# Gathers of 104 rows instead of 78 in a recommender kernel, issued one at a time, with indices placed by TensorE

## The chip, the cores and the metric

The kernel runs on 8 cores of one Trainium2 chip. Each core has its own engines: TensorE (PE in the profile, its weight loads PEld), VectorE (DVE), ScalarE (ACT), GpSimd (POOL) and SyncE (SP). The cores share nothing while they run; each takes 256 of the 2048 samples. The metric is the time on the device of the slowest core, in microseconds.

## The reference

A sample has 13 numeric and 26 categorical features, each made a token of 64 elements. A numeric token is the number times a weight row plus a bias row; a categorical token is a row looked up in a table of 1250 rows, one table per feature. Three attention layers with two heads follow, and one dot product over all tokens with a sigmoid:

```python
num_emb = num_features[:, :, None] * W_num[None] + b_num[None]
cat_emb = cat_tables[jnp.arange(NUM_CAT), cat_features]
x = jnp.concatenate([num_emb, cat_emb], axis=1)          # 2048 x 39 x 64, float32
for l in range(3):
    x = _interact(x, W_Q[l], W_K[l], W_V[l], W_O[l], W_Res[l])
logits = x.reshape(2048, -1) @ W_final.T + b_final
return jax.nn.sigmoid(logits.squeeze(-1))
```

`_interact` projects queries, keys and values, takes softmax(QK/sqrt(32)) over the 39 tokens of the sample, mixes the values, projects the result and adds `x @ wres.T`.

## The kernel before, in words

**Tiling.** A group holds six samples: two halves (T = 2, which sit side by side in the 64 + 64 elements of the partition axis) of three samples (J = 3). A chunk is two groups (G = 2), twelve samples. A core has 43 groups and so 22 chunks; the last has one group. A chunk's tokens are an array of 128 partitions (half, element) by 234 columns (group, feature, sample): per group 78 columns of categorical tokens (26 x 3) and 39 of numeric ones.

**How tokens come in.** The host lays out the categorical indices as 78 rows (feature, sample) by 88 columns (chunk, group, half). VectorE turns them into row numbers of all 26 tables taken as one, in five steps counted by the semaphore `idx_step` (L748 to L756); the last writes `row_sb`. `gather` (L210 to L217) issues one indirect DMA for each column: 78 table rows of 64 elements, one per partition, into `tok_cat`. A chunk needs four, 86 in all. GpSimd also makes the numeric tokens, by `multiply_numbers` (`tok_mul`) and `add_bias` (`tok_num`). `turn(c)` on TensorE waits for the four gathers and the numeric tokens and transposes them by matmuls against an identity: one for each group's 78 rows (L312), one for the numeric tokens (L315), into one PSUM bank `ps_x`. ScalarE and VectorE then take `ps_x` apart into a high and a low part (`x_hi`, `x_lo`) and into `x_diag`, whose last piece (`diag_ready[0]`) frees `ps_x` for the next turn.

**Order of the work.** Every engine's program is written out by hand over the same steps i = -3 to 25, and semaphores alone tie them together. In step i, `this` is chunk i, `ahead1` to `ahead3` the chunks after it and `past1` to `past4` those before. A step holds layer 0 of chunk i, layer 1 of i - 1, layer 2 of i - 2 and the end of i - 3 and i - 4. So PE interleaves `score(0)`, `project_keys(1)`, `project_values(0)`, `mix_values(1)`, `skip_into(0)`, `turn(i + 1)`, `score(1)` and so on. After a `score(n)` VectorE takes the maxima (`top`, L694) and subtracts them (`probs`, L701); these signal `sub_ready`, for which ScalarE's exponential (L609) waits, and after it the next `score` on PE, which writes the same bank.

**GpSimd's step.** Its program at L279 to L296 issues, in step i: the second two gathers of chunk i + 3, `multiply_numbers` and `add_bias` of i + 2, `multiply_skip` (`skip`) of i - 2, the first two gathers of chunk i + 3, and `multiply_worth` (`gain`) of i - 2. The last waits for ScalarE's `worth` and for the exponential of layer 2 and so ties GpSimd to the other engines. Before the steps it clears and masks constants, waits for `idx_step` 5, issues the four gathers of chunk 0, makes chunk 0's numeric tokens and issues two gathers of chunk 1.

**The start of the others.** PE multiplies weights (L400 for the keys, L407 and L409 for the values), turns chunk 0 when GpSimd's masks (`masks_made`) and the gathers are there, and multiplies the last weights (L419). VectorE copies the products (L767, L773, L776) and splits them into high and low parts (L782: `key_lo` and others).

Of the kernel before, what the change touches and what calls it, by code (L numbers as in the profile page):

```python
# [36 lines left out]
NUM_ROWS = J * NUM_NUM  # L37

# [12 lines left out]
def recsys_attention(nc, num, cat, tables, w_key, w_val, wres_t, w_fin, b_fin, out):  # L51
    with ExitStack() as ctx:
# [6 lines left out]
        def sem(name):  # L59
            return ctx.enter_context(nc.semaphore(name))  # L60
# [31 lines left out]
        row_sb = sb("row_sb", [CAT_ROWS, COLS], U32)  # L92
        num_in = sb("num_in", [G * NUM_ROWS, CHUNKS * T + 2 * E])
        num_sb, num_w, num_b = num_in[:, 0:CHUNKS * T], num_in[:, CHUNKS * T:CHUNKS * T + E], num_in[:, CHUNKS * T + E:]
        tok_cat = sb("tok_cat", [CAT_ROWS, CHUNKS, G, T, E])
# [49 lines left out]
        idx_step = sem("idx_step")  # L145
        mul_done = sem("mul_done")
        num_ready = sem("num_ready")

        gathered = [sem(f"gathered{k}") for k in range(2)]
# [38 lines left out]

        def even(ng):

            return ng * TOK + ng * TOK % 2

        with nc.Block() as block:
# [15 lines left out]
            def _(pool):  # L209
                def gather(c, ns):  # L210

                    for n in ns:
                        if n < groups_in(c) * T:
                            pool.indirect_dma_start(  # L214
                                out=tok_cat[:, c, n // T, n % T, :], out_offset=None, in_=tab_rows,
                                in_offset=bass.IndirectOffsetOnAxis(ap=row_sb[:, c * NT + n:c * NT + n + 1], axis=0),
                            ).then_inc(gathered[c % 2], 16)  # L217
# [40 lines left out]
                nc.gpsimd.memset(ident[:], 0.0)  # L258
                nc.gpsimd.memset(same[:], 1.0).then_inc(blank, 1)
# [7 lines left out]
                                        pattern=[[F, J]], channel_multiplier=-1)  # L267
                for x in x_diag:
# [8 lines left out]
                gather(1, range(NT // 2))  # L277

                for i in STEPS:  # L279
                    ahead3, ahead2, ahead1, this, past1, past2, past3, past4 = chunks_at(i)  # L280
                    if ahead3:

                        if ahead3 >= 2:
                            pool.wait_ge(x_turned, ahead3 - 1)
                        gather(ahead3, range(NT // 2, NT))
                    if ahead2:
                        multiply_numbers(ahead2)
                        add_bias(ahead2)
                    if past2 is not None:
                        multiply_skip(past2)  # L290
                    if ahead3 is not None and ahead3 >= 2:

                        pool.wait_ge(x_turned, ahead3 - 1)
                        gather(ahead3, range(NT // 2))
                    if past2 is not None:
                        multiply_worth(past2)  # L296

                for k in range(2):
                    pool.wait_ge(gathered[k], 16 * T * sum(groups_in(c) for c in range(k, CHUNKS, 2)))

            @block.tensor
            def _(pe):
                def turn(c):

                    ng = groups_in(c)
                    pe.wait_ge(gathered[c % 2], 16 * T * (c // 2 * G + ng))
# [8 lines left out]
                    nc.tensor.transpose(ps_x[:, 0:G * TOK].rearrange("p (g x) -> p g x", g=G)[:, 0:ng, CAT_ROWS:TOK],  # L315
                                        tok_num[0:rows, c % 2].rearrange("p t e -> p (t e)"), ident[0:rows, 0:rows]).then_inc(x_turned, 1)
# [80 lines left out]
                for h, ps in enumerate((ps_key, ps_t)):  # L397
# [4 lines left out]
                    last.then_inc(key_prod, 1)  # L402
                pe.wait_ge(vo_loaded, 16)
# [7 lines left out]

                pe.wait_ge(masks_made, 1)
                turn(0)


# [111 lines left out]
            def _(act):  # L527
# [3 lines left out]
                def tokens(ng, rows):  # L531
# [368 lines left out]
```

## Time and profile before

| | us |
|---|---|
| median of 3 runs | 280.76 (280.43 to 281.32) |
| the profiled execution | 283.34 |
| its span on the slowest core, core 1 | 281.4 |
| its spans on the eight cores | 267.9 to 281.4 |
| busy on core 1: PE | 253.9 (90%) |
| PEld | 234.2 (83%) |
| ACT | 223.5 (79%) |
| DVE | 221.1 (79%) |
| POOL | 155.1 (55%) |
| POOL's gathers (L214), 86 | 85.8 |

The profiled execution is one run with the profiler on; its span is the time from the first to the last instruction of a core, and what lies around it belongs to the run but to no engine. Busy times of engines overlap. In a timeline each row has the start in us from the span's beginning, how long the row lasted (several like instructions are merged, with their count), engine, line, operation, the tile written and the tiles read with their shapes, and in brackets how long the engine idled before and who ended that.

### The profile page before, as it was taken

How to read it: one execution, taken by the hardware profiler on the slowest of the kernel's cores; microseconds unless marked ns; L12 is line 12 of the kernel's file. 1: busy time of each engine (PE TensorE's matmuls, PEld its weight loads, DVE VectorE, ACT ScalarE, POOL GpSimd, SP SyncE). 2: the span in 40 equal slices, each digit the busy share in tenths (PEclk: the TensorE clock that was granted, in tenths of full speed). 3: DMA queues.
4: the chain of work that ended last, by engine and by line, in shares of the span. 5: the costliest groups of instructions: out<-in, count | busy, mean ns of one | idle time of the engine just before them, and what ended most of it. 6: DMA issues, size and time to landing. Idle time of an engine off the chain costs nothing.

```text
span 281.4 us, 7152 instructions; the slowest of 8 cores (267.9 to 281.4 us)
## 1 busy us (share of the span) xinstructions
PE 253.9 (90%) x2655; PEld 234.2 (83%) x2655; DVE 221.1 (79%) x624; ACT 223.5 (79%) x556; POOL 155.1 (55%) x187
## 2 busy tenths in 40 slices
PE   4387899999999999999999999999999999999851
PEld 4375889999899898988988999889889899998741
DVE  7451468879898898798988987989889889889762
ACT  2234489898898898988989989889889899998740
POOL 6888156385484674855846747548467444202230
PEclk9996599999999999999999999999999999999965
DMA  3000000000000000000000000000000000000000
GB/s 71 12 14 15 6 13 8 9 9 8 9 8 9 11 9 8 9 8 9 8 9 11 9 8 9 8 10 9 9 11 8 8 6 2 1 2 3 0 0 0
DMA packets 3651, 2.66 MB, mean 9 GB/s; under 512 B 2230, under 2 KB 3490, under 8 KB 3618
## 3 DMA queue, kind: packets, MB, share of 16 engines
q0 software_dynamic: 2752, 1.73, 3.0%
q1 hardware_dynamic: 617, 0.28, 0.6%
q8 instruction: 21, 0.34, 0.5%
q10 hardware_dynamic: 249, 0.20, 0.3%
q14 instruction: 12, 0.10, 0.1%
HBM read 2.20 MB, written 0.00 MB: 8 GB/s over the span
## 4 chain that ended last, share of the span: by engine, by line
PE 82%; DVE 4%; ACT 4%; issue 4%; POOL 1%; another core or an unknown queue 1%; DMA 1%; POOLq 0%; DVEq 0%
PE ps_s L371 21%; PE ps_y L386 14%; PE ps_val L321 10%; PE ps_t L362 8%; PE ps_key L339 6%; PE ps_y L321 6%; PE ps_key L343 5%; PE ps_key L340 5%; PE ps_worth L321 4%; ACT mix L601 2%; DMA tok_cat<-in_tables,row_sb 1%; PE ps_x L312 1%; POOL tok_cat L214 1%; ACT probs L609 1%
## 5 line engine op out<-in xcount | busy, mean ns | idle before, releaser
L214 POOL DMA_INDIRECT tok_cat<-in_tables,row_sb x86 | 85.8, 997 | 30.5 <-issue 19.0
L252 POOL TENSOR_TENSOR gain<-probs,worth 78x468 f32<-78x468 f32 (+1 forms) x22 | 30.5, 1386 | 85.2 <-ACT worth L529 85.2
L371 PE MATMUL ps_s<-keys,x_diag 128*78 128x78 f32 x774 | 68.2, 239 | 6.0 <-issue 5.9
L371 PEld LDWEIGHTS ps_s<-keys,x_diag 128*78 128x78 f32 x774 | 62.3, 154 | 10.9 <-issue 9.8
L601 ACT ACTIVATE mix<-ps_t,same 117x312 f32<-117x312 f32 (+1 forms) x132 | 60.6, 522 | 4.1 <-PE ps_t L362 4.1
L694 DVE TENSOR_REDUCE top<-ps_s 78x6 f32<-78x234 f32 x129 | 45.4, 390 | 20.6 <-PE ps_s L371 20.3
L609 ACT ACTIVATE probs<-probs 78x468 f32<-78x468 f32 (+1 forms) x66 | 38.3, 584 | 22.2 <-DVE probs L701 17.6
L676 DVE TENSOR_REDUCE den<-probs 78x12 f32<-78x468 f32 (+1 forms) x66 | 40.9, 623 | 12.5 <-ACT probs L609 10.0
L386 PE MATMUL ps_y<-mix,vals 117*64 117x117 f32 x688 | 45.0, 272 | 1.3 <-ACT mix L601 1.2
L701 DVE TENSOR_TENSOR probs<-ps_s,top 78x234 f32<-78x234 f32 x129 | 45.0, 387 | 0.1
L339 PE MATMUL ps_key<-x_hi,key_hi 128*128 128x234 f32 (+1 forms) x132 | 42.2, 320 | 2.1 <-ACT x_hi L529 2.1
L386 PEld LDWEIGHTS ps_y<-mix,vals 117*64 117x64 f32 x688 | 35.1, 137 | 7.2 <-issue 2.0
L529 ACT ACTIVATE keys<-ps_key 128x468 f32<-128x468 f32 (+1 forms) x66 | 36.8, 558 | 4.4 <-remote 1.0
L343 PE MATMUL ps_key<-x_lo,key_hi 128*128 128x234 f32 (+1 forms) x132 | 37.6, 285 | 0.0
L340 PE MATMUL ps_key<-x_hi,key_lo 128*128 128x234 f32 (+1 forms) x132 | 37.1, 281 | 0.0
L529 ACT ACTIVATE x_diag<-ps_y 64x234 f32<-64x234 f32 (+1 forms) x88 | 31.9, 362 | 1.0 <-DVE x_lo L715 0.5
L687 DVE TENSOR_TENSOR probs<-probs,inv 78x468 f32<-78x468 f32 (+1 forms) x44 | 30.9, 702 | 0.8
L339 PEld LDWEIGHTS ps_key<-x_hi,key_hi 128*128 128x128 f32 x132 | 25.9, 196 | 2.8 <-issue 2.6
L362 PE MATMUL ps_t<-ident,probs 78*117 78x78 f32 x172 | 25.4, 269 | 2.2 <-DVE probs L687 2.2
L343 PEld LDWEIGHTS ps_key<-x_lo,key_hi 128*128 128x128 f32 x132 | 26.2, 199 | 0.4 <-issue 0.2
L321 PE MATMUL ps_val<-val_hi,x_hi 128*117 128x256 f32 x86 | 26.3, 306 | 0.0
L340 PEld LDWEIGHTS ps_key<-x_hi,key_lo 128*128 128x128 f32 x132 | 26.2, 198 | 0.0
(105 smaller groups left out, 487.9 us busy)
## 6 DMA issues: line engine op xcount, KB each, us to landing
tok_cat<-in_tables,row_sb POOLq DMA_INDIRECT x86
key_in<-in_w_key ACTq DMA_DIRECT2D x1, 144.0 KB, 2.7
val_in<-in_w_val SPq DMA_DIRECT2D x1, 144.0 KB, 3.5
res_w<-in_wres_t SPq DMA_DIRECT2D x2, 32.0 KB
num_in<-in_num ACTq DMA_DIRECT2D x1, 52.4 KB
fin_in<-in_w_fin SPq DMA_DIRECT2D x1, 41.8 KB
cat_sb<-in_cat SPq DMA_DIRECT2D x1, 27.1 KB
fin_b<-in_b_fin ACTq DMA_DIRECT2D x1, 0.3 KB
```

Of the source, the lines that this page charges most:

```text
L214: pool.indirect_dma_start(out=tok_cat[:, c, n // T, n % T, :], out_offset=None, in_=tab_rows, in_offset=bass.IndirectOffsetOnAxis(ap=row_s ...
L321: last = nc.tensor.matmul(out, w_parts[w], x_parts[x], start=(k == 0), stop=(stop and k == 2), skip_group_check=True)
L339: nc.tensor.matmul(to, w_high, high, start=True, stop=False, skip_group_check=True)
L340: nc.tensor.matmul(to, w_low, high, start=False, stop=False, skip_group_check=True)
L343: last = nc.tensor.matmul(to, w_high, low, start=False, stop=True, skip_group_check=True)
L362: last = nc.tensor.transpose(ps_t[0:TOK, k:k + QROWS], probs[n][:, g, h, :, :].rearrange("p j k -> p (j k)"), ident[0:QROWS, 0:QROWS])
L371: last = nc.tensor.matmul(ps_s[0:QROWS, k:k + H * F], x_diag[n][:, g, j, :, :].rearrange("p t q -> p (t q)"), keys[n][:, g, j, :, :].rearr ...
L386: last = nc.tensor.matmul(ps_y[n][E * t:E * (t + 1), g * TOK:(g + 1) * TOK], vals[n][:, g, t, h, :], mix[n][:, g * H + h, :, t, :], start= ...
L529: return nc.scalar.activation(to, of, ACT.Copy)
L601: last = nc.scalar.activation(mix[n][:, 0:k, j, :, :].rearrange("p n t q -> p n (t q)"), mix_t[:, 0:k, 0:QROWS], ACT.Copy, scale=same[0:TO ...
L694: nc.vector.tensor_reduce(top[n][:, g].rearrange("p j h -> p (j h)"), ps_s[0:QROWS, g * J * H * F:(g + 1) * J * H * F].rearrange("p (r k) ...
L701: last = nc.vector.tensor_tensor(probs[n][:, g].rearrange("p h j k -> p j h k"), ps_s[0:QROWS, g * J * H * F:(g + 1) * J * H * F].rearrang ...
```

## The change

The 78 categorical rows of a group are split: the first 52 (`MAIN_GROUP`) of both groups of a chunk make one gather of 104 rows per half, and the last 26 (`REST_GROUP`) of the four groups of two chunks make one gather of 104 rows per half. Two chunks need four main gathers and two rest gathers, six in place of eight; all 22 chunks take 66, the empty second group of the last chunk included. Row numbers must then lie on the partitions where the gathers want them: after `idx_step` 5 PE multiplies `row_f` by 0/1 matrices (`place_main`, two matmuls; `place_rest`, four) into PSUM, and VectorE copies the results as integers (`row_main`, `row_rest`). GpSimd makes these matrices by two fills and three selects. An even chunk is turned by main, rest and numeric transposes, an odd one by main and numeric ones; each chunk has its own half of `ps_x`. In a step GpSimd issues three gathers: one ahead of the numeric tokens, one ahead of `skip`, one ahead of `gain`. Gathers wait for `x_turned` of the chunk that used their semaphore before. The diff, cut to what does this:

```diff
+MAIN_GROUP = 2 * CAT_ROWS // 3
+REST_GROUP = CAT_ROWS - MAIN_GROUP
+WIDE = G * MAIN_GROUP
+BLOCKS = 2 * G
+PAIRS = CHUNKS // 2
...
-                def gather(c, ns):
-
-                    for n in ns:
-                        if n < groups_in(c) * T:
-                            pool.indirect_dma_start(
-                                out=tok_cat[:, c, n // T, n % T, :], out_offset=None, in_=tab_rows,
-                                in_offset=bass.IndirectOffsetOnAxis(ap=row_sb[:, c * NT + n:c * NT + n + 1], axis=0),
-                            ).then_inc(gathered[c % 2], 16)
+                def gather_main(c, t):
+
+                    if c >= 4:
+                        pool.wait_ge(x_turned, c - 3)
+                    pool.indirect_dma_start(
+                        out=tok_main[:, c, t, :], out_offset=None, in_=tab_rows,
+                        in_offset=bass.IndirectOffsetOnAxis(ap=row_main[:, c, t:t + 1], axis=0),
+                    ).then_inc(main_in[c % 4], 16)
+
+                def gather_rest(m, t):
+                    if m >= 2:
+                        pool.wait_ge(x_turned, 2 * m - 3)
...
+                def gather_next(i, k):
+
+                    m, odd = (i + 3) // 2, (i + 3) % 2
+                    if 1 <= m < PAIRS:
+                        if odd == 0:
+                            if k < 2:
+                                gather_main(2 * m, k)
+                            else:
+                                gather_rest(m, 0)
+                        elif k == 0:
+                            gather_rest(m, 1)
+                        else:
+                            gather_main(2 * m + 1, k - 1)
...
+                nc.gpsimd.memset(place_main[:], 0.0)
+                nc.gpsimd.memset(place_rest[:], 0.0)
...
-                pool.wait_ge(idx_step, 5)
-                gather(0, range(NT))
+                pool.wait_ge(main_idx, 1)
+                for t in range(T):
+                    gather_main(0, t)
+                pool.wait_ge(rest_idx, 1)
+                for t in range(T):
+                    gather_rest(0, t)
                 pool.wait_ge(num_loaded, 16)
                 multiply_numbers(0)
                 add_bias(0)
-                gather(1, range(NT // 2))
+                for t in range(T):
+                    gather_main(1, t)
 
                 for i in STEPS:
                     ahead3, ahead2, ahead1, this, past1, past2, past3, past4 = chunks_at(i)
-                    if ahead3:
-
-                        if ahead3 >= 2:
-                            pool.wait_ge(x_turned, ahead3 - 1)
-                        gather(ahead3, range(NT // 2, NT))
+                    gather_next(i, 0)
                     if ahead2:
                         multiply_numbers(ahead2)
                         add_bias(ahead2)
+                    gather_next(i, 1)
                     if past2 is not None:
                         multiply_skip(past2)
-                    if ahead3 is not None and ahead3 >= 2:
-
-                        pool.wait_ge(x_turned, ahead3 - 1)
-                        gather(ahead3, range(NT // 2))
+                    gather_next(i, 2)
                     if past2 is not None:
                         multiply_worth(past2)
...
-                    for g in range(ng):
-                        nc.tensor.transpose(ps_x[:, g * TOK:g * TOK + CAT_ROWS],
-                                            tok_cat[:, c, g, :, :].rearrange("p t e -> p (t e)"), ident[0:CAT_ROWS, 0:CAT_ROWS])
+                    nc.tensor.transpose(x[:, :, 0:MAIN_GROUP], tok_main[:, c].rearrange("p t e -> p (t e)"), ident[0:WIDE, 0:WIDE])
+                    if c % 2 == 0:
+                        nc.tensor.transpose(ps_x[:, 0:BLOCKS * TOK].rearrange("p (n x) -> p n x", n=BLOCKS)[:, :, MAIN_GROUP:CAT_ROWS],
+                                            tok_rest[:, m].rearrange("p t e -> p (t e)"), ident[0:WIDE, 0:WIDE])
...
+                pe.wait_ge(idx_step, 5)
+                pe.wait_ge(places_made, 2)
+                for g in range(G):
+                    last = nc.tensor.matmul(ps_s[0:WIDE, 0:CHUNKS * T], place_main[0:MAIN_GROUP, g, :],
+                                            row_f[0:MAIN_GROUP].rearrange("p (c g t) -> p g c t", g=G, t=T)[:, g],
+                                            start=(g == 0), stop=(g == G - 1), skip_group_check=True)
+                last.then_inc(idx_placed, 1)
+                for k in range(BLOCKS):
...
-                nc.vector.tensor_scalar(row_sb[:], cat_f, base_f, None, ALU.add).then_inc(idx_step, 1)
+                nc.vector.tensor_scalar(row_f[:], cat_f, base_f, None, ALU.add).then_inc(idx_step, 1)
+                dve.wait_ge(idx_placed, 1)
+                nc.vector.tensor_copy(row_main[:].rearrange("p c t -> p (c t)"), ps_s[0:WIDE, 0:CHUNKS * T]).then_inc(main_idx, 1)
+                dve.wait_ge(idx_placed, 2)
+                nc.vector.tensor_copy(row_rest[:].rearrange("p m t -> p (m t)"), ps_x[0:WIDE, 0:PAIRS * T]).then_inc(rest_idx, 1)
```

## Rows read from the trace of the kernel before

**Rows 1.** All cores: span from first to last instruction, mean granted TensorE clock.

```profile
core 1: 281.4 us, clock 0.961
...
core 4: 268.9 us, clock 0.984
```

**Rows 2.** Busy time by stretch, core 4: length, engines' busy us, granted clock, DMA, GB/s.

```profile
100.00:150.00 50.00, 50.00 (x566) 47.41 (x565) 45.81 (x129) 47.61 (x117) 32.74 (x36) 1.00 0.04 9
```

**Rows 3.** The number turns: timeline row and tile's row, core 1, then core 4.

```profile
43.42 0.23 PE L315 MATMUL ps_x<-ident,tok_num 78*128 78x78 f32 x1
...
L315 PE MATMUL ps_x<-ident,tok_num x22: 229/229/336, 12.5 to 244.3; 78*128 78x78 f32 x21, 39*128 39x39 f32 x1
...
40.20 0.23 PE L315 MATMUL ps_x<-ident,tok_num 78*128 78x78 f32 x1
...
L315 PE MATMUL ps_x<-ident,tok_num x22: 229/230/339, 12.5 to 232.6; 78*128 78x78 f32 x21, 39*128 39x39 f32 x1
```

**Rows 4.** Timeline of core 1, one step around `score(0)`: PE, GpSimd and VectorE.

```profile
105.87 0.99 POOL L214 DMA_INDIRECT tok_cat<-in_tables,row_sb  x1 [0.19 <-issue]
107.13 0.96 POOL L214 DMA_INDIRECT tok_cat<-in_tables,row_sb  x1 [0.27 <-issue]
...
106.15 1.03 PE L371 MATMUL ps_s<-keys,x_diag 128*78 128x78 f32 x12
...
107.94 0.71 DVE L694 TENSOR_REDUCE top<-ps_s 78x6 f32<-78x234 f32 x2 [0.99 <-PE ps_s L371]
...
109.93 0.30 PE L312 MATMUL ps_x<-ident,tok_cat 78*128 78x78 f32 x2
...
110.59 0.61 PE L371 MATMUL ps_s<-keys,x_diag 128*78 128x78 f32 x6 [0.29 <-issue]
```

**Rows 5.** Timeline of core 4, the same step: GpSimd, PE and VectorE.

```profile
104.79 1.46 POOL L252 TENSOR_TENSOR gain<-probs,worth 78x468 f32<-78x468 f32 x1 [2.47 <-ACT worth L529]
...
108.72 0.42 POOL L223 TENSOR_TENSOR tok_mul<-num_in 78x128 f32<-78x128 f32 x1
...
109.93 0.64 POOL L242 TENSOR_TENSOR skip<-x_end,skip_w 128x234 f32<-128x234 f32 x1
...
112.05 0.96 POOL L214 DMA_INDIRECT tok_cat<-in_tables,row_sb  x1 [0.30 <-issue]
...
111.12 1.00 PE L371 MATMUL ps_s<-keys,x_diag 128*78 128x78 f32 x12
...
112.16 0.71 DVE L694 TENSOR_REDUCE top<-ps_s 78x6 f32<-78x234 f32 x2 [0.33 <-PE ps_s L371]
```

**Rows 6.** Timeline of core 1, the first two turns, and the strings of gathers beside them.

```profile
11.81 0.99 POOL L214 DMA_INDIRECT tok_cat<-in_tables,row_sb  x1 [0.18 <-issue]
...
12.93 0.37 ACT L529 ACTIVATE x_hi<-ps_x 128x234 fp32r<-128x234 f32 x1 [3.51 <-PE ps_x L315]
...
20.34 0.23 PE L315 MATMUL ps_x<-ident,tok_num 78*128 78x78 f32 x1
...
22.80 0.37 ACT L529 ACTIVATE x_hi<-ps_x 128x234 fp32r<-128x234 f32 x1 [1.61 <-remote]
```

**Rows 7.** The chain that ended last, core 1, from the indices to the last landing.

```profile
4.34 0.27 DVE row_sb L756
...
4.93 1.14 POOL tok_cat L214
...
8.79 3.33 DMA tok_cat<-in_tables,row_sb
```

**Rows 8.** Timeline of core 1's start: GpSimd, PE and VectorE.

```profile
2.16 1.34 POOL L269 MEMSET x_diag<- 128x468 f32 x3
...
5.17 0.42 PE L400 MATMUL ps_t<-key_in 32*128 32x64 f32 x1
...
8.79 1.87 POOL L214 DMA_INDIRECT tok_cat<-in_tables,row_sb  x1 [0.27 <-issue]
...
8.89 0.94 DVE L782 TENSOR_TENSOR key_lo<-key_w,key_hi 128x768 fp32r<-128x768 f32 x1
```

More of the change, by code:

```diff
@@ L37 @@
 NUM_ROWS = J * NUM_NUM
+MAIN_GROUP = 2 * CAT_ROWS // 3
+REST_GROUP = CAT_ROWS - MAIN_GROUP
+WIDE = G * MAIN_GROUP
+BLOCKS = 2 * G
+assert BLOCKS * REST_GROUP == WIDE and CHUNKS % 2 == 0
+PAIRS = CHUNKS // 2
 PARTS = -(-GROUPS * J // P)
@@ L145, in recsys_attention @@
         idx_step = sem("idx_step")
+        places_made = sem("places_made")
+        idx_placed = sem("idx_placed")
+        main_idx = sem("main_idx")
+        rest_idx = sem("rest_idx")
         mul_done = sem("mul_done")
         num_ready = sem("num_ready")
-        gathered = [sem(f"gathered{k}") for k in range(2)]
+        main_in = [sem(f"main_in{k}") for k in range(4)]
+        rest_in = [sem(f"rest_in{k}") for k in range(2)]
         x_turned = sem("x_turned")
@@ L288, in _ @@
                         add_bias(ahead2)
+                    gather_next(i, 1)
                     if past2 is not None:
                         multiply_skip(past2)
-                    if ahead3 is not None and ahead3 >= 2:
-                        pool.wait_ge(x_turned, ahead3 - 1)
-                        gather(ahead3, range(NT // 2))
+                    gather_next(i, 2)
                     if past2 is not None:
                         multiply_worth(past2)
+                for k in range(4):
+                    pool.wait_ge(main_in[k], 16 * T * len(range(k, CHUNKS, 4)))
                 for k in range(2):
-                    pool.wait_ge(gathered[k], 16 * T * sum(groups_in(c) for c in range(k, CHUNKS, 2)))
+                    pool.wait_ge(rest_in[k], 16 * T * len(range(k, PAIRS, 2)))
             @block.tensor
@@ L402, in _ @@
                     last.then_inc(key_prod, 1)
+                pe.wait_ge(idx_step, 5)
[6 more added lines that the diff above has]
+                for k in range(BLOCKS):
+                    last = nc.tensor.matmul(ps_x[0:WIDE, 0:PAIRS * T], place_rest[:, k, :],
+                                            row_f[:].rearrange("p (m k t) -> p k m t", k=BLOCKS, t=T)[:, k],
+                                            start=(k == 0), stop=(k == BLOCKS - 1), skip_group_check=True)
+                last.then_inc(idx_placed, 1)
                 pe.wait_ge(vo_loaded, 16)
@@ L412, in _ @@
                 pe.wait_ge(masks_made, 1)
+                pe.wait_ge(rest_idx, 1)
                 turn(0)
@@ L529, in copy, with tokens @@
                     return nc.scalar.activation(to, of, ACT.Copy)
-                def tokens(ng, rows):
-                    return ps_x[rows, 0:ng * TOK].rearrange("p (g f j) -> p g j f", g=ng, j=J)
+                def tokens(c, rows):
+                    return ps_x[rows, token_cols(c)].rearrange("p (g f j) -> p g j f", g=G, j=J)[:, 0:groups_in(c)]
                 def sums(n, ng, rows):
@@ L557, in take_x_halves @@
                     act.wait_ge(lo_ready[0], c + 1)
-                    take_halves(0, ng, [tokens(ng, rows) for rows in half_rows])
+                    take_halves(0, ng, [tokens(c, rows) for rows in half_rows])
                 def take_y_high(n, c):
@@ L713, in low_part @@
                     else:
-                        whole = ps_x[:, 0:ng * TOK].rearrange("p (g f j) -> p g j f", g=ng, j=J)
+                        whole = ps_x[:, token_cols(c)].rearrange("p (g f j) -> p g j f", g=G, j=J)[:, 0:ng]
                     nc.vector.tensor_tensor(x_lo[n][:, 0:ng].rearrange("p g (j f) -> p g j f", j=J), whole,
```

35 lines of the change are left out of this document (28 added, 7 removed).

## The prediction

> **What bounds the kernel now.** I read the page first, then the spans of all cores, a middle stretch by busy time, the events of one step on a slow core and on a fast one, and last the start.
>
> The page shows a TensorE kernel: PE's busy time leads, and the chain that ended last is mostly PE. But the metric is the slowest of eight cores, and the cores differ: core 1 takes 281.4 us, core 4 only 268.9, at mean granted clocks of 0.961 and 0.984 [rows 1]. The program is the same on each, so 12.5 us of core 1's span aren't matmuls. Core 4 is bound by PE alone: from 100 to 150 us it is busy for 50.00 of 50 us, at a granted clock of 1.00 [rows 2]. Core 1 waits.
>
> The number turns place the loss. From the fourth to the last of the 22 turns, 18 steps, core 1 needs 244.3 - 43.42 = 200.9 us or 11.16 a step, core 4 232.6 - 40.20 = 192.4 or 10.69 [rows 3]. That is 8.5 us; up to the fourth turn core 1 had lost 3.2, and the rest goes at the end.
>
> One step of each core shows what happens. On core 1 the twelve matmuls of `score(0)` run from 106.15 and end at 107.18; VectorE's `top`, which waits for nothing else, starts only at 107.94, 0.76 us later, and PE idles 0.29 us before its next scores [rows 4]. On core 4 the matmuls start at 111.12, end at 112.12, and `top` starts at 112.16, at once [rows 5]. What lies beside the late signal is a gather: GpSimd starts a pair, at 105.87 and 107.13, and the matmuls end 0.05 us after the second began [rows 4]. Core 4 has the second of its pair at 112.05, in the same place, and isn't hurt [rows 5]; so it takes the gather and core 1.
>
> The start says more. On core 1 GpSimd issues six gathers one behind the other, the first at 11.81. ScalarE takes PE's first turn at 12.93, as soon as it is done, though that gather is just 1.1 us old. PE's second turn is done at 20.57, behind all six and a seventh; ScalarE starts on it at 22.80, after idling for 1.61 us [rows 6]. So I read it as PE's signals on such a core being held up behind gathers that queue: not by the first of a string, but from the second on.
>
> **The change part by part.**
>
> *Fewer gathers, apart from each other.* 86 gathers of 78 rows become 66 of 104. One takes 0.96 us of GpSimd [rows 4, 5]. For 104 rows no row exists: between 0.96 (nothing per row) and 0.96 x 104/78 = 1.28 (all of it per row); I take 1.06, nearer to the only size shown. A step has three instead of four, and GpSimd idles 2.47 us of a step on core 4 even now [rows 5], so it stays far from being the bound. More matters where they stand. The order in a step was gather, gather, `tok_mul`, bias, skip, gather, gather; it becomes gather, `tok_mul` and bias, gather, skip, gather. From core 4's rows: gain ends at 106.25 and a gather starts 0.19 us behind a tensor operation [rows 4, 5], at 106.44, done by 107.5; `tok_mul` and bias take 1.21 us, until 108.7; the second gather runs from 108.9 to 110.0, skip with its 0.64 until 110.6, and the third gather starts at about 110.8. `score(0)` ends at 112.12. No two gathers touch any more, and the second of a pair, begun 0.07 us before that end, is gone. If strings are the cause, core 1's steps go from 11.16 to 10.69: -8.5 us. Below that nothing is to be won, since PE is then as full as on core 4; the other bound is 0 (rivals 1 and 3). Late next is PE itself. `tok_mul`, bias and skip move against VectorE's work, and the new waits of gathers on `x_turned` reach four chunks back: I cost both at nothing, under the 2.47 us of idle GpSimd; without that cover they would cost what they last.
>
> *Token turns.* Two chunks had four turns over 78 columns and two number turns; they get three over 104 and the same two. Two turns of 78 take 0.30 us where one alone has 0.23, so one adds 0.07 [rows 3, 4]. By columns 4 x 78 = 3 x 104, no change; by instructions it is one fewer in each of 11 pairs, -0.8 us. [...]
>
> *The start.* Now the indices are ready at 4.61, the first gather starts at 4.93, the fourth at 8.79 and lands 3.33 us later, and the number turn follows at 12.5 [rows 3, 7]. Then TensorE places the indices in between. Its key products last until 5.6; of six small matmuls of 0.42 us, one behind the other, the first two give the main indices at some 6.0; VectorE's copy takes about 0.27, as `row_sb` did, and GpSimd begins 0.32 behind, as now: 6.6 [rows 7, 8]. That is +1.7. The bounds are +1.0 (PE places as soon as the indices are there) and +2.5 (GpSimd's masks are late: two fills and three selects, at most of 416 columns, come ahead of the fills of `x_diag`, which take 1.34 for three of 468 columns from 2.16 on [rows 8]; five such add up to 2.2, so the masks are there at 4.4, just in time). `masks_made` moves to 5.8, before any turn. On VectorE the weights stand behind the two new waits and move by some 2 us; `key_lo`, which starts at 8.89 [rows 8], ends near 12, ahead of the first turn at 14, which hides it; past 14 it would cost what it is late. PE's value products wait for the placing, about 1.3 us, under the same cover. Four gathers still stand before the first turn; their rows add 4 x 0.1 (0 to 1.3). The fourth took 1.87 us beside `key_lo` with its 0.94 [rows 8]; both move alike, so I leave that (bounds -0.9 and 0). Sum +2.1, between +0.1 and +3.8.
>
> The Trainium skill (SBUF — State Buffer, Who interferes with whom) says that a VectorE instruction with two SBUF inputs and a GpSimd instruction that reads SBUF exclude each other for a whole instruction. The trace agrees: 0.91 us more than the 0.96 of the others, beside an instruction of 0.94. By that rule the loss stays whole or goes whole, and the start would cost +2.1 or +1.2.
>
> *The strings in the start.* Strings of four, six and four become four, three and three. The late turn cost ScalarE 1.61 us [rows 6]; of that I take -1.0 (0 to -1.6).
>
> **The sum.** The profiled execution has 283.34, of which 281.4 are the span and 1.94 lie around it. 283.34 + 2.1 - 8.5 + 0 - 1.0 = 275.9. The median of the runs, 280.76, is 2.58 below this execution; taken off whole, that gives 273.3. The floor from the other side is core 4: 268.9 + 1.94 + 2.1 = 272.9, and a core that still starts 3.2 us late ends at 276.1. I take 274.0, with 271 to 277 for this case alone.
>
> **Rivals.**
>
> 1. *Every gather holds PE's signals late in its own time, and the second of a pair only marks the moment.* On core 1 the signal comes 2.07 us after the first of the pair began (105.87 to 107.94), so a hold from 1.26 to 2.07 us after each gather's start explains the row as well [rows 4]. The third gather of a step starts at 110.8 in core 4's time, or up to 0.6 us later with longer gathers; it would hold the end of `score(0)` at 112.12 if it starts before 110.86, which is so for gathers below about 1.0 us. Then a step loses what it loses now, and the start is paid on top: 280.76 + 2.1 = 282.9, slower. For it: the trace has no gather that stands alone. Against it: the turn that came 2.2 us late in the start was done 0.4 us after a gather began, and one gather's tail of 0.8 us can't make that [rows 6].
>
> The Trainium skill (Perfetto Trace Analysis, DMA Instruction — SWDGE (GPSIMD)) says that the recorded end of such an instruction tells of the last descriptor written, not of the data moved. The landing 3.33 us after an issue of 1.87 agrees [rows 7, 8]; by that rule a hold behind the recorded end is possible, which is rival 1 with its 282.9.
>
> 2. *Collisions stay in part:* the gathers move against PE, and another signal (the turned probabilities, a key projection) meets one in every other step. Half of the 8.5 us comes back: 274.0 + 4.3 = 278.3.
>
> 3. *Core 1's late signal has nothing to do with gathers.* All 8.5 us stay, the start costs 2.1, and strings and turns give up to 2.4 back: about 280.8, no change.
>
> **How the numbers follow.** The forecast has 0.60, rival 1 0.18, rival 2 0.15, rival 3 0.07. Less than 0.3% (0.84 us) can't be told from no change. Faster by more: 0.60 + 0.15, and 0.01 of rival 3, 0.76; no change 0.06; slower 0.18. The range that leaves out 2 in 10 goes from 270.5 (the floor with the smallest start and shorter turns) to 281.0: it takes in rivals 2 and 3 and leaves out rival 1. The likeliest case has its own 271 to 277.
>
> **What would show it.** If right: the turns of the slow cores come 10.7 us apart in the middle, `top` of layer 0 starts within 0.1 us of the matmuls' end, PE is busy for nearly 50 of 50 us from 100 to 150 on every core, the slowest core ends within some 4 us of core 4, and core 4 itself ends about 2 us later than now. The first gather starts near 6.6, the first turn near 14. Wrong would be a 104-row gather above 1.3 us, a first turn after 16, `top` idling behind a gather that stands alone, or steps above 11 us on any core.

## The result, and the profile after

The changed kernel takes 272.12 us, median of 4 runs (271.56 to 272.52), where the kernel before takes 281.04 beside it (280.43 to 282.59): a ratio of 0.967, with a 95% interval of 0.963 to 0.972. Its profiled execution took 271.56. I had written 274.0, with a range of 270.5 to 281.0. The direction and the cause were right; two terms of the sum were not, and one that belongs to it I had not seen at all.

The cores now agree. This is the view of all cores, span and mean granted clock, against [rows 1]:

```profile
core 1: 268.6 us, clock 0.972
...
core 4: 268.8 us, clock 0.979
...
core 7: 269.7 us, clock 0.987
```

Core 1 is 12.8 us shorter, core 4 hardly moved. The medians differ by 8.9 us only: the profiled execution of the kernel before took 2.58 us more than its median, and I come back to what was its own. What core 1 lost in the middle is gone. The rows of the number turn, with the first and the last start, of core 1 and then of core 4, against [rows 3]:

```profile
L374 PE MATMUL ps_x<-ident,tok_num x22: 231/232/336, 14.2 to 233.8; 78*128 78x78 f32 x21, 39*128 39x39 f32 x1
...
L374 PE MATMUL ps_x<-ident,tok_num x22: 231/232/336, 14.2 to 234.1; 78*128 78x78 f32 x21, 39*128 39x39 f32 x1
```

And the timeline of core 1, its fourth turn and then one step around `score(0)`, against [rows 3, 4]:

```profile
41.63 0.23 PE L374 MATMUL ps_x<-ident,tok_num 78*128 78x78 f32 x1
...
107.84 1.02 POOL L245 DMA_INDIRECT tok_rest<-in_tables,row_rest  x1 [0.19 <-issue]
...
110.01 1.02 POOL L237 DMA_INDIRECT tok_main<-in_tables,row_main  x1 [0.18 <-issue]
...
111.89 1.02 POOL L237 DMA_INDIRECT tok_main<-in_tables,row_main  x1 [0.18 <-issue]
112.47 1.00 PE L430 MATMUL ps_s<-keys,x_diag 128*78 128x78 f32 x12
113.50 0.70 DVE L766 TENSOR_REDUCE top<-ps_s 78x6 f32<-78x234 f32 x2 [0.47 <-PE ps_s L430]
```

From 41.63 to 233.84 core 1 now needs 192.2 us for 18 steps, 10.68 each, where it needed 200.9. The third gather begins 1.58 us ahead of the end of `score(0)` at 113.47, and `top` starts 0.03 us behind that end, not 0.76. From 100 to 150 us PE of core 1 is busy for 50.00 of 50 us at a granted clock of 1.00, as core 4 was in [rows 2].

Core 1 alone would not show it, since the cores that lose are not the same four on every chip (below), and the only two late signals of this trace lie on cores 5 and 7, by 0.53 and 0.64 us at 32.5 us. So I read core 5 too: its 18 steps take 192.2 us as well, `score(0)` ends at 114.23 with a gather begun at 112.64, and `top` starts at 114.27. All eight cores have steps of 10.62 and 10.72 us in turn.

At the start core 1 has paid for it. Timeline of GpSimd, VectorE and PE, against [rows 7, 8]:

```profile
3.81 1.46 DVE L828 TENSOR_SCALAR row_f<-cat_all 78x88 f32<-78x88 f32 x1
...
5.62 0.92 PE L465 MATMUL ps_s<-row_f,place_main 52*104 52x44 f32 x4
...
6.57 0.20 DVE L830 CAST row_main<-ps_s 104x44 uint32<-104x44 f32 x1 [1.30 <-PE ps_s L465]
7.10 1.17 POOL L237 DMA_INDIRECT tok_main<-in_tables,row_main  x1 [1.40 <-DVE row_main L830]
...
11.04 0.98 POOL L245 DMA_INDIRECT tok_rest<-in_tables,row_rest  x1 [0.27 <-issue]
12.05 1.13 POOL L268 TENSOR_TENSOR tok_mul<-num_in 78x128 f32<-78x128 f32 x1
...
13.86 0.41 PE L369 MATMUL ps_x<-ident,tok_main 104*128 104x104 f32 x1 [2.93 <-POOL tok_num L278]
```

The first gather begins at 7.10 instead of 4.93, the first number turn at 14.23 instead of 12.49. What PE waits for last has changed: before, it was the fourth gather's landing, 3.33 us behind 8.79 [rows 7]; now it is `tok_num`.

At the end something had been in no row of mine. The instructions at the closing line of the program, for GpSimd's and SyncE's queues (duration, start), of core 4 in the kernel before:

```profile
L193 POOLq DRAIN  x1: 7560/7560/7560, 261.1 to 261.1; - x1
...
L193 SPq DRAIN  x1: 7/7/7, 266.5 to 266.5; - x1
```

and of core 4 in the changed kernel:

```profile
L216 POOLq DRAIN  x1: 5752/5752/5752, 262.9 to 262.9; - x1
...
L216 SPq DRAIN  x1: 7/7/7, 268.4 to 268.4; - x1
```

Behind its last tensor operation GpSimd closes its queue with a drain. It took 7.56 us with 86 gathers and 5.75 with 66, which is 0.090 us for each gather fewer. Before, it ended the span: 261.1 + 7.56 = 268.7 of 268.9, while SyncE had been done at 266.5. Now both end nearly together, at 268.6 and 268.4. Core 4 has given 1.7 us at the start and got 1.8 back at the end.

### The profile page after: what moved, and what is told of

Read it like the earlier page. It is cut to its first block, busy times and chain, and to the rows that moved or that the text cites. A ratio compares the mean times of both kernels' runs of the same rounds, so it can differ in the third digit from the quotient of the medians.

```text
span 269.7 us, 7158 instructions; the slowest of 8 cores (268.5 to 269.7 us)
## 1 busy us (share of the span) xinstructions
PE 249.4 (92%) x2657; PEld 233.6 (87%) x2657; DVE 220.1 (82%) x626; ACT 225.1 (83%) x556; POOL 135.8 (50%) x172
## 4 chain that ended last, share of the span: by engine, by line
PE 83%; DVE 5%; ACT 4%; POOL 3%; issue 2%; DMA 1%; POOLq 0%; DVEq 0%
PE ps_s L430 20%; PE ps_y L445 15%; PE ps_val L380 10%; PE ps_t L421 8%; PE ps_y L380 6%; PE ps_key L398 6%; PE ps_key L402 5%; PE ps_key L399 5%; PE ps_worth L380 5%; ACT mix L673 2%; DMA key_in<-in_w_key 1%; DVE den L748 1%; ACT probs L681 1%; DVE probs L759 1%; POOL tok_main L237 1%
## 5 line engine op out<-in xcount | busy, mean ns | idle before, releaser
L430 PE MATMUL ps_s<-keys,x_diag 128*78 128x78 f32 x774 | 66.8, 236 | 2.3 <-issue 1.7
L237 POOL DMA_INDIRECT tok_main<-in_tables,row_main x44 | 45.2, 1028 | 10.3 <-issue 8.4
L681 ACT ACTIVATE probs<-probs 78x468 f32<-78x468 f32 (+1 forms) x66 | 38.4, 584 | 12.3 <-DVE probs L773 11.8
L402 PE MATMUL ps_key<-x_lo,key_hi 128*128 128x234 f32 (+1 forms) x132 | 36.9, 280 | 0.0
L759 DVE TENSOR_TENSOR probs<-probs,inv 78x468 f32<-78x468 f32 (+1 forms) x44 | 27.8, 632 | 0.8
L421 PEld LDWEIGHTS ps_t<-ident,probs 78*117 78x117 f32 x172 | 21.5, 184 | 6.2 <-issue 4.5
```

The source lines that it names most:

```text
L237: pool.indirect_dma_start(out=tok_main[:, c, t, :], out_offset=None, in_=tab_rows, in_offset=bass.IndirectOffsetOnAxis(ap=row_main[:, c, t ...
L402: last = nc.tensor.matmul(to, w_high, low, start=False, stop=True, skip_group_check=True)
L421: last = nc.tensor.transpose(ps_t[0:TOK, k:k + QROWS], probs[n][:, g, h, :, :].rearrange("p j k -> p (j k)"), ident[0:QROWS, 0:QROWS])
L430: last = nc.tensor.matmul(ps_s[0:QROWS, k:k + H * F], x_diag[n][:, g, j, :, :].rearrange("p t q -> p (t q)"), keys[n][:, g, j, :, :].rearr ...
```

## The experiments

Theory 1 is the prediction's: PE's signals are late behind a gather that follows directly on another. The rivals: the number of gathers; their place beside the end of `score(0)`; the prediction's own rival 1, a late signal behind every gather. Each trace that has late signals has them on four of the eight cores at most: 0 to 3 in the kernel before and in the first four experiments, 4 to 7 on the chip of the next four; on the third chip cores 0 to 3 are the long ones by their spans in the kernel before. Each experiment's kernel is read on a core of those four.

**The pair back.** The gathers of a step, in GpSimd's program:

```
 gather_next(i, 0); mul, bias
-gather_next(i, 1)
 skip
+wait val_ready[1] >= past1 + 1
+gather_next(i, 1)
 gather_next(i, 2)
```

> The changed kernel with one thing back: its second and third gather of a step stand directly behind each other, held by a wait on layer 1's values so that the third starts about 7.6 us after the number turn, 0.1 to 0.25 us ahead of the end of score(0) (7.80 in the changed kernel); still 66 gathers of 104 rows. Theory 1 (PE's signals are held behind a gather that directly follows another): top of layer 0 starts 0.5 to 0.7 us late on some cores, their steps go from 10.68 to 11.2 or 11.3, time 278 to 281 us. Rival (what helped was the number of gathers, 8 to 6 for two chunks, or their size): steps stay at 10.7 or lose a part only, 272 to 274.

It took 281.2 us, ratio 1.003 (1.000 to 1.007): all of the gain is gone, with 66 gathers of 104 rows. Timeline of core 1:

```profile
114.99 1.02 POOL L237 DMA_INDIRECT tok_main<-in_tables,row_main  x1 [1.57 <-ACT vals L602]
115.31 1.03 PE L431 MATMUL ps_s<-keys,x_diag 128*78 128x78 f32 x12
116.28 0.98 POOL L237 DMA_INDIRECT tok_main<-in_tables,row_main  x1 [0.27 <-issue]
117.09 0.71 DVE L767 TENSOR_REDUCE top<-ps_s 78x6 f32<-78x234 f32 x2 [0.98 <-PE ps_s L431]
```

The scores end at 116.34, 0.06 us behind the start of the second gather of the pair; `top` starts 0.75 us later. That is [rows 4] again. The steps of core 1 are 11.12 and 11.32 in turn, those of core 5 10.62 and 10.72. Number and size of the gathers are out.

**One gather in the same place.**

```
 gather_next(i, 0); mul, bias; gather_next(i, 1); skip
+wait skip_summed >= past2 + 1
 gather_next(i, 2)
```

> The changed kernel with its third gather of a step held by a wait on the sum of the skip products, so that it starts about 7.55 us after the number turn, 0.15 to 0.25 us ahead of the end of score(0), and stands alone there. Theory 1: no signal of PE is late, steps 10.7, 272 us as the changed kernel. Rival (the place beside the end of score(0) matters, string or not): top late by some 0.6 us, steps 11.2 or 11.3 on some cores, 278 to 281. My prediction's rival 1 (a hold of 1.26 to 2.07 us behind every gather) would find the score's signal too early for its window and give 272, with later signals of PE held instead.

272.17 us, ratio 0.971 (0.966 to 0.975). Core 1:

```profile
112.33 1.00 PE L431 MATMUL ps_s<-keys,x_diag 128*78 128x78 f32 x12
113.20 1.02 POOL L237 DMA_INDIRECT tok_main<-in_tables,row_main  x1 [1.62 <-DVE partial_skip L794]
113.37 0.70 DVE L767 TENSOR_REDUCE top<-ps_s 78x6 f32<-78x234 f32 x2 [0.47 <-PE ps_s L431]
```

The scores end 0.13 us behind the start of a gather that stands alone, and `top` follows at once. The place is out too.

**The kernel before with its four gathers singly.**

```
-gather(ahead3, (2, 3)); mul; bias; skip; gather(ahead3, (0, 1))
+gather(ahead3, (2,)); mul; gather(ahead3, (3,)); bias
+gather(ahead3, (0,)); skip; gather(ahead3, (1,))
```

> The kernel before, with its four gathers of a step issued singly between the tensor operations of GpSimd; 86 gathers of 78 rows, the old start, the old turns. Theory 1: steps of 10.69 on all cores, first turn at 12.5 as before, so 1.7 us ahead of the changed kernel at the start; GpSimd's closing drain lasts 7.6 us again (0.088 a gather), 1.8 more than in the changed kernel, and ends the span; 271 to 273 us. Rival (number or size of the gathers): 278 to 281, as before.

273.74 us, ratio 0.976 (0.970 to 0.982). Core 1:

```profile
111.96 1.00 PE L374 MATMUL ps_s<-keys,x_diag 128*78 128x78 f32 x12
112.56 0.99 POOL L214 DMA_INDIRECT tok_cat<-in_tables,row_sb  x1 [0.18 <-issue]
113.00 0.71 DVE L697 TENSOR_REDUCE top<-ps_s 78x6 f32<-78x234 f32 x2 [0.20 <-issue]
```

The scores end 0.40 us behind the start of a gather, and `top` starts 0.04 later. The steps are 10.69 on all cores, with 86 gathers: a new order of a few lines gives most of what the change gives. It stays 1.6 us above the changed kernel, on the medians. GpSimd's drain takes 7.55 us and ends the span 4.0 us behind the last operation on `y` (2.3 to 2.7 in the changed kernel), and cores 0 to 3 lose 1 to 2 us against the others in their first three steps, where the strings of the start still stand. My 271 to 273 left the second out.

**A pair where there is room.** The first two gathers of a step directly behind each other, the third alone:

```
 gather_next(i, 0)
+gather_next(i, 1)
 mul, bias
-gather_next(i, 1)
 skip; gather_next(i, 2)
```

> The changed kernel with its first two gathers of a step directly behind each other (starts near 2.1 and 3.4 us after the number turn), the third alone. Theory 1: the signals that PE gives between 3.4 and 5 us after the turn (score(2) ends at 4.07) are held on some cores until about 4.2 or 5.0, seen in the trace; top of layer 2 is late, but VectorE and PE have some room there: 272 to 275 us. Rival (only the end of score(0) is sensitive to gathers for another reason): no signal late, 272.

272.31 us, ratio 0.970 (0.966 to 0.975). The signals are late all the same. The trace holds each count of a semaphore; set against the end of the matmul that gives it, all 32 signals that core 3's PE gave within 1.5 us of the second gather's start between 45 and 225 us came late, by 0.32 us on the mean. They cost nothing: one of them is `score(2)`'s, and VectorE comes to that `top` about 1 us behind the scores' end also where the signal is on time (109.74 and 110.72 on core 1 of the changed kernel). A late signal has a price only where an engine waits for that signal.

**What separates two gathers: an operation, or time?** So far a harmful gather was one with 0.3 us of idle GpSimd and no operation ahead of it. The first of two kernels puts an operation between the pair:

```
 gather_next(i, 1)
+nc.gpsimd.memset(pad[:, past2, :], 0.0)     # 8 columns
 gather_next(i, 2)
```

> The kernel of the pair (second and third gather behind each other, third beside the end of score(0)), with one memset of 8 columns on GpSimd between the two: an operation of some 0.1 us, so that the gap between the two gathers stays near 0.3 to 0.4 us. Theory 1a (what holds PE's signals is that two gathers stand in GpSimd's queue with no other operation of GpSimd between them): no late signal, 272 us. Theory 1b (what counts is the time between the end of one and the start of the next, 0.27 to 0.30 us in all strings so far, 1.1 us and more in all that did no harm): late as with the bare pair, steps of 11.2 on some cores, 281 us.

281.27 us, ratio 1.001 (0.999 to 1.004). Core 5, one of the late four on that chip:

```profile
115.87 1.02 POOL L238 DMA_INDIRECT tok_main<-in_tables,row_main  x1 [1.57 <-ACT vals L605]
116.18 1.03 PE L434 MATMUL ps_s<-keys,x_diag 128*78 128x78 f32 x12
116.90 0.12 POOL L350 MEMSET pad<- 128x8 f32 x1
117.20 1.00 POOL L238 DMA_INDIRECT tok_main<-in_tables,row_main  x1 [0.18 <-issue]
118.02 0.71 DVE L770 TENSOR_REDUCE top<-ps_s 78x6 f32<-78x234 f32 x2 [1.03 <-PE ps_s L434]
```

The operation changes nothing: the second gather still starts 0.31 us behind the first one's end, and `top` 0.81 us behind the scores' end. The other kernel puts time between them and no operation:

```
-gather_next(i, 1)
 skip
+gather_next(i, 1)
+wait skip_summed >= past2 + 1
 gather_next(i, 2)
```

> The changed kernel with its second and third gather of a step in one string, with no operation between, but the third held by a wait on the sum of the skip products: the second starts near 5.0 us after the number turn and the third near 7.6, some 1.5 us behind the second's end, and beside the end of score(0) (7.80). Theory 1a (no operation between): late signals, steps 11.2 on some cores, 281 us. Theory 1b (time between): none, 272 us.

272.05 us, ratio 0.971 (0.967 to 0.974), core 5 again:

```profile
111.03 1.21 POOL L237 DMA_INDIRECT tok_main<-in_tables,row_main  x1 [0.19 <-issue]
...
112.88 1.00 PE L432 MATMUL ps_s<-keys,x_diag 128*78 128x78 f32 x12
113.84 0.98 POOL L237 DMA_INDIRECT tok_main<-in_tables,row_main  x1 [1.60 <-DVE partial_skip L795]
113.92 0.71 DVE L768 TENSOR_REDUCE top<-ps_s 78x6 f32<-78x234 f32 x2 [0.39 <-PE ps_s L432]
```

The scores end 0.04 us behind the start of the second gather, and `top` is on time. So in the steps it is the time between. PE's signals within 1.7 us of a gather's start, from 45 to 225 us, counted in the semaphore events by the gap between the end of the gather ahead and that start (some events are missing in some traces; late is over 0.12 us):

| kernel, core | gap, us | signals seen | late | mean of the late, us |
|---|---|---|---|---|
| before, 1 | 0.3 | 79 | 76 | 0.49 |
| the pair back, 1 | 0.3 | 47 | 47 | 0.57 |
| the pair with a fill, 5 | 0.3 | 47 | 47 | 0.62 |
| before, singly, 1 | 0.6 | 15 | 0 | |
| before, singly, 1 | 0.8 to 0.9 | 56 | 1 | 0.49 |
| changed, run again, 5 | 0.9 | 44 | 0 | |
| one gather late, 1 | 1.2 and 2.3 | 70 | 0 | |
| pair apart, 5 | 1.6 | 48 | 0 | |

For a pair in the steps the hold ends somewhere between 0.33 and 0.62 us. I did not measure closer.

In the start that limit does not hold. Core 1 of the kernel before with single gathers, behind four gathers that stand 0.27 us apart until 17.72:

```profile
18.35 0.99 POOL L214 DMA_INDIRECT tok_cat<-in_tables,row_sb  x1 [0.18 <-issue]
20.02 0.97 POOL L214 DMA_INDIRECT tok_cat<-in_tables,row_sb  x1 [0.18 <-issue]
20.34 0.34 PE L318 MATMUL ps_x<-ident,tok_num 78*128 78x78 f32 x1
23.52 0.37 ACT L532 ACTIVATE x_hi<-ps_x 128x234 fp32r<-128x234 f32 x1 [0.91 <-remote]
```

The gaps ahead of these two gathers are 0.63 and 0.68 us, with an operation in each, and the signal of the turn that ended at 20.68 still came 2.82 us late in the semaphore events. So a string of four leaves something behind that a gap of 0.6 us does not clear.

**A start without placing.** Chunks 0 and 1 by eight gathers of 78 rows, from indices that VectorE makes; the placing behind the value products; `x_diag` filled by VectorE:

```
+for n in range(NT): gather_first(0, n)       # tok_cat, row_sb
+mul(0); bias(0); gather_first(1, 0); mul(1); gather_first(1, 1); bias(1)
+gather_first(1, 2); gather_first(1, 3)
-main and rest gathers of chunk 0, main of chunk 1; x_diag fills on GpSimd
 ...
+place_main, place_rest matmuls into ps_y[1], behind the value products
```

> The changed kernel with a start of its own: chunks 0 and 1 are gathered by eight gathers of 78 rows whose indices VectorE makes directly, as in the kernel before; TensorE places the indices of the later chunks behind its value products, and VectorE fills x_diag instead of GpSimd, so that row_sb has no fill of GpSimd beside it. 68 gathers. Expected from the start that I measured: first gather near 4.9 instead of 7.1, first turn 12.5 instead of 14.2, drain of GpSimd 5.9, span 1.6 us shorter on every core: 270.5 us. Rival: the string of gathers in the start holds PE's signals on some cores, as it did before, and gives back about 1 us there: 271.3 to 271.6; or the fills and the copies on VectorE come in the way of the weights and the first turn does not move the steps: 272.

275.66 us, ratio 0.984 (0.981 to 0.987): slower than the changed kernel. Cores 0 to 3 of the profiled execution took 265.8 to 266.5, which is what I had expected, but cores 5 and 7 took 273.0 and 272.1. Core 5:

```profile
16.70 0.96 POOL L254 DMA_INDIRECT tok_cat<-in_tables,row_sb  x1 [0.27 <-issue]
...
21.68 0.98 POOL L248 DMA_INDIRECT tok_rest<-in_tables,row_rest  x1 [0.27 <-issue]
...
24.32 1.83 PE L463 MATMUL ps_y<-mix,vals 117*64 117x117 f32 x16 [1.38 <-issue]
...
30.29 0.37 ACT L617 ACTIVATE x_hi<-ps_y 128x234 fp32r<-128x234 f32 x1 [3.92 <-remote]
```

I had put eight gathers with two operations between them into the time from 11.8 to 22.7; six of them, from 15.46 on, stand 0.27 us apart, and ScalarE later waits 3.92 us for a signal whose giver the profile doesn't name; the products that it then reads, `ps_y`, were done at 26.15. Core 5's first three steps take 34.1 us, core 0's 27.2. Part of that is TensorE's clock: from 24.1 to 34.1 us it was granted 0.50 on core 5 (1.2 GHz of 2.4), after PE had idled 1.29 and 1.38 us, and 0.85 on core 0. At that level core 5's key products start 0.21 us apart, at the full clock core 0's 0.11. I did not part this from the waits. It is the first rival that I had written, at 5.2 us over my 270.5 instead of about 1.

**The changed kernel again,** on that chip, for the comparison:

> The changed kernel as it is, beside the one with the direct start, so that 1 us between the two can be told: 272.1 us, steps of 10.68, first turn near 14.2, drain 5.75.

271.92 us (271.81 to 272.15), ratio 0.969 (0.967 to 0.972).

**The same start with its gathers spaced.** A fill of 600 columns ahead of each gather that had only a gather ahead of it:

```
+def space(): nc.gpsimd.memset(pad[:], 0.0)   # 128 x 600
 gather_first(1, 2)
+space()
 gather_first(1, 3)
 ...   # and likewise in the steps before skip and worth begin
```

> The kernel with the direct start, with a fill of 600 columns on GpSimd (some 0.6 us) ahead of each gather that had none but a gather ahead of it, from chunk 1's last gather to the sixth step, so that no two gathers after the first four come closer than about 0.6 us. Theory 1b (the time between gathers decides): no step of the start is late on any core, first turn 12 us, all spans near the 266 us that the four undisturbed cores had with the direct start, 268 to 269.5 us. Rival (the second and third steps of two cores were late for another reason, such as the placing of the indices or the copies on VectorE): those steps stay at 14.3 and 10.8 to 11.8, 275 us.

270.65 us, ratio 0.967 (0.964 to 0.971). The steps of 14 us are gone; core 1 of the profiled execution still loses 2.8 us in its first step, behind the string of the first four: its signals at 11.95 and 13.38 came 1.39 and 2.57 us late, though the gathers beside them had gaps of 1.84 and 0.61 us. So my theory 1b, by which no step of the start would be late, fails there. The other runs have all spans within 267.7 and 269.6. But this is 1.2 us over the upper end of what I expected: my condition also put three fills behind the last gain, from 260.54 on core 2, so that the drain begins at 262.31. The next kernel has the last chunk's gain on VectorE:

```
-if past2 is not None: multiply_worth(past2)
+if past2 is not None and past2 < CHUNKS - 1: multiply_worth(past2)
+# VectorE, ahead of head_logits(CHUNKS - 1): the same product
```

> The same with the last chunk's gain on VectorE, so that GpSimd's drain (5.83 us for 68 gathers, begun right behind the last gain) begins behind the last skip, some 2 us earlier, and no longer ends the span. Expected from the ends measured: the drain then ends 1.6 us ahead of SyncE's branch, and the span ends with the output's DMA, 0.7 to 0.8 us sooner than in the kernel beside it; 267.5 to 268.5 us. If the drain lasts until the end anyway (it waits for something else than its gathers), no change between the two.

268.55 us, ratio 0.960 (0.956 to 0.963). The step is 2.1 us, not 0.7 to 0.8, since the fills behind the last gain are hidden as well. To part the two, both kernels without these fills:

```
-if past3 is None and i > -2: space()
+if -2 < i < 3: space()
```

> The kernel with the spaced start, without three fills that my edit had also put behind GpSimd's last gain, where nothing is left to space; they held its drain back by 1.7 to 1.8 us (260.54 to 262.31 on one core). If the drain of 5.8 us behind GpSimd's last instruction ends the span: spans 1.8 us shorter, 268.9 us. If the end is set elsewhere: 270.6 as before.

269.23 us, ratio 0.959 (0.955 to 0.963), 1.4 us less than with the fills by the medians, on another chip, and 2.3 by the ratios; I had expected 1.8. Closing line of core 1:

```profile
L222 POOLq DRAIN  x1: 5828/5828/5828, 260.6 to 260.6; - x1
...
L222 SPq DRAIN  x1: 7/7/7, 265.8 to 265.8; - x1
```

> The same with the last chunk's gain on VectorE. The drain then begins behind the last skip and is over ahead of the output's DMA: 0.4 to 0.7 us under the kernel beside it, 268.2 to 268.6 us, and no different from the one that had both the fills and the gain on VectorE (268.55), whose drain was hidden already.

268.89 us, ratio 0.958 (0.954 to 0.962). Core 0:

```profile
L222 POOLq DRAIN  x1: 6085/6085/6085, 257.5 to 257.5; - x1
...
L222 SPq DRAIN  x1: 7/7/7, 265.1 to 265.1; - x1
```

Without the gain the drain is over at 263.5, 1.6 us ahead of SyncE, so SyncE ends the span; with it the drain ends at 266.5, 0.6 us behind SyncE. The median of the eight spans falls from 266.4 to 265.7, but the medians of the times differ by 0.34 us and their intervals overlap, so what the last gain alone gives isn't settled: SyncE's wait for the output varies by more (the span ends 1.8 us behind `y` on most cores, 3.5 on core 1). That the drain sets the end while the last gain is on GpSimd is shown by the fills. The last three kernels, 268.55 to 269.23, beat both kernels compared above: some 3 us under the changed one, 12 under the one before.

## Why the prediction was right, and where it was not

*Steps, -8.5.* Right in mechanism and size: 18 steps went from 200.9 to 192.2 us on core 1, -8.7, and the pair back has 201.1 there. The prediction had the cause from four rows; the pair back, the single gather in the same place and the single order of the kernel before show it, and the fill and the gap make it sharper than I had it: not that gathers touch in the program, but that the second begins within about 0.3 us of the first one's end.

*Rival 1* (every gather holds) is refuted by the single gather with a score's end 0.13 us behind its start, and by the table: none of 118 signals behind gaps of 1.2 us and more is late, up to 1.7 us behind the gather's start, and on the same two cores none of the signals further off either. It rested on the row where a signal came 2.07 us behind the first gather; that gather was innocent. Rivals 2 and 3 would have left late tops or long steps on some core; there are none.

*Gathers, 1.06 us each (0.96 to 1.28).* 1.02 measured. I had the third gather of a step begin at about 110.8 in core 4's time, 1.3 us ahead of the scores' end; it is 1.58 to 1.67, since `tok_mul` and bias take 0.94 us, not 1.21.

*The start, +2.1.* +1.74 on core 1 (12.49 to 14.23). The parts were less good than the sum. The first gather came at 7.10, not 6.6: I had counted two placing matmuls for the main indices and given them 0.42 us, the price of one; the trace has four instructions on PE, 0.92 us from 5.62 on. I had also left out what stretches the index chain. `row_f` took 1.46 us beside GpSimd's select and `x_diag` fills, where `row_sb` had 0.27 in [rows 7]; it was done at 5.27, and only PE's key products, which last until 5.6, covered that. In the direct start, where no fill stands beside it, it takes 0.26 us. In the other direction the fourth gather took 0.98 us instead of 1.87 of [rows 8], because `key_lo` had moved to 12 us; `tok_mul` stood beside it instead and took 1.13 us, where it takes 0.40 to 0.42 in the steps. The Trainium skill (SBUF — State Buffer, Who interferes with whom), which the prediction used for +1.2 or +2.1, fits both rows: the loss left the gather whole, and fell on the next GpSimd operation that reads SBUF. The chain of the start, which I had ended with the gather's landing, now ends with `tok_num`, which is made from `tok_mul`.

*Turns, 0.* Core 4's step went from 10.69 to 10.68: by columns, as in the sum.

*Strings in the start, -1.0 (0 to -1.6).* Mis-sized for the profiled execution. Core 1's first three steps went from 43.42 - 12.49 = 30.9 us to 41.63 - 14.23 = 27.4, -3.5. I had priced one wait of ScalarE, 1.61 us in [rows 6], and the text above it said that core 1 had lost 3.2 us by its fourth turn: for this execution that number was the term. The 27.4 are what core 4 needed before (40.20 - 12.47 = 27.7), so nothing of the loss is left. But much of it was this execution's own: cores 0, 2 and 3 needed 27.4, 29.5 and 28.7 us in it. Nor is it all waiting for signals. From 23.8 to 33.8 us core 1's TensorE was granted 0.50 of its clock, after PE had idled 1.45 and 0.66 us, and core 4's 1.00. How much the clock cost I did not part. That strings can take as much is shown by the direct start, where one wait behind six gathers lasted 3.92 us.

*The end, no term.* Missed. The prediction had core 4 end about 2 us later; it ended 0.1 us earlier. The span of core 4 did not end with the last tensor operation but with a drain that is longer with more gathers, and 20 fewer gathers gave 1.8 us. The chain of waits does not show it, since it is no tensor operation; the instructions at the closing line do.

So the 1.9 us between 274.0 and 272.1 are mostly the drain's. The floor that I had built from core 4, 272.9, becomes 270.7 with 1.8 less for the drain and 0.4 less for the start, and the slowest core lies 0.9 over core 4: 271.6, as the profiled execution measured. By the sum of core 1's terms the measured ones give 283.34 + 1.7 - 8.7 - 3.5 - 1.8 = 271.0 for it. By the medians they give 280.76 + 1.7 - 8.7 - 1.8 = 272.0 with nothing for strings, where 272.1 was measured. So the 2.58 that I took off for the median was in the main what strings had cost core 1 in that execution; taking off another 1.0 for strings counted some of it twice, and this made up for part of the drain that I had missed. That the forecast came so near is luck to that extent.

What stays open: what in the chip holds the signals, why on four cores only, where between 0.33 and 0.62 us the limit lies for a pair, and why behind a longer string larger gaps do not help. That signals come out some 0.8 or 1.5 us behind the second gather's start, and later in a longer string, is seen and not explained; nor is one late signal, by some 0.3 us, behind a gap of 1.8 us on each of cores 0 to 3 of the kernel before, nor the one in the table behind a gap of 0.9 us, which the other three cores have at the same place.

## What to carry to other kernels

Leave time, not just an operation, between two indirect gathers of GpSimd: for a pair in the steps 0.6 us was enough here and 0.3 was not, and a cheap reordering of a few lines did it. Behind a string of four even 0.6 us was not enough, so break up the long strings first. A signal that arrives late is worth chasing only where an engine already waits for it; place the gathers that must stand close where no waited-for signal falls. And read the end of the span on every queue: with many gathers a GpSimd drain can outlast the kernel's own tail, and moving the last operation off GpSimd, or gathering in fewer pieces, takes it away.

## What the runs showed of the hardware that I had not expected

GpSimd's closing drain was longer with more gathers issued: 7.55 to 7.56 us for 86, 5.77 to 6.09 for 68, 5.72 to 5.75 for 66, some 0.09 us a gather from 66 to 86; the spread among kernels of 68 shows that something else counts too. In the steps, PE's signals on four of eight cores came up to 0.97 us late when they fell within some 1.6 us of a gather that began 0.27 to 0.33 us behind another one's end, and in the starts, behind strings of four and more, up to 3.2 us; on the other four the same gathers did nothing. By the spans of the kernel before, which four they are differed between chips and not between executions. Small operations of VectorE on one SBUF input were stretched beside fills of GpSimd, which read nothing: `cat_all` took 1.08 us beside the `x_diag` fills in the kernel before and 0.20 in the changed one, where the fills came later and `row_f` took 1.46 beside them; with the fills on VectorE it took 0.25 to 0.26.
